# Twelve subtractions of an fp16 split handed from VectorE to GpSimd in a four-layer convolution kernel

## The diff under test

The two calls per stage of `low_after` leave VectorE's list `beside(k)` and go to GpSimd's program, ahead of its `add_grid` for unit 0 of the same branch. The function itself covers both images in one call again. What is computed, its order against the cast and the convolution, and the semaphores stay. GpSimd's part of a 7x7 stage is then: low halves of K = 3, four grids, low halves of K = 5, four grids.

```diff
-LOW_AT = (78, 252)
...
-        def low_after(e, done, images=(0, 1)):
+        def low_after(e, done):
 
-            for s in images:
+            for s in range(2):
                 e.wait_ge(s_hs.sem, s_hs.at(done + 3 + s))
                 tick(e)
                 e.tensor_tensor(hs[:, s, :, :, 1], xin[:, s, :].rearrange("p (a b) -> p a b", a=H), hs[:, s, :, :, 0], ALU.subtract).then_inc(s_hp.sem, 1)
...
                 for c, (gj, unit) in enumerate(blocks):          # gpsimd(e)
+                    if g == 2 and unit == 0:
+                        low_after(e, pr * 10 + 10 + 4 * gj)
                     add_grid(e, gj, unit, q_of(c), ring_of(c)[1])
...
                     if g == 2:                                   # vector(e), beside(k)
-                        for gj, k0 in enumerate(LOW_AT):
-                            if k - k0 in (0, 3) and not final:
-                                low_after(e, pr * 10 + 10 + 4 * gj, ((k - k0) // 3,))
                         if k == 4 * ITEMS1:
                             decide(e, 2, job_of(2))
```

## The computation

```python
def deform_block(x, ow, ob, dw, pw, pb, K):
    pad = K // 2
    offsets = conv2d(x, ow, ob, pad)
    out = deform_depthwise(x, offsets, dw, K, pad)     # bilinear samples at the offsets, times dw
    return conv2d(out, pw, pb, 0)
...
c3, c5, c7 = jnp.split(x, 3, axis=1)
out = jnp.concatenate([out3, out5, out7], axis=1)
return out * se_weight(out, fc1_w, fc2_w)
...
x = x + _L1_conv_ref(_gn(x), ...)      # x: 8 images, 384 channels, 32 x 32 pixels
```

## Baseline

| | |
|---|---|
| median of 3 runs | 5824.16 us (5821.25 to 5831.5) |
| profiled execution, its own time | 5831.5 us |
| its span in the trace | 5829.7 us |
| granted TensorE clock, mean over the span | 0.968 |
| TensorE matmul busy | 5268.3 us, 90% |
| VectorE busy | 4626.7 us, 79% |
| ScalarE busy | 3625.7 us, 62% |
| GpSimd busy | 429.2 us, 7% |

### One profiled run, no edit

How to read it: one execution, slowest core, us unless ns; L and a number is a source line. 1 busy time by engine, 2 the same in 40 slices (tenths; PEclk the granted TensorE clock), 3 DMA queues, 4 the chain that set the end, 5 groups by cost and what they waited for, 6 DMA issues and landing times. The chain is left out here.

```text
span 5829.7 us, 116424 instructions
## 1 busy us (share of the span) xinstructions
PE 5268.3 (90%) x44140; PEld 3684.1 (63%) x44140; DVE 4626.7 (79%) x10443; ACT 3625.7 (62%) x4965; POOL 429.2 (7%) x670
## 2 busy tenths in 40 slices
PE   5999999999996798999989999899998996998898
PEld 2545545545542466887668876688766994554787
DVE  5988888888886689988999888998899993443333
ACT  2767667767765377867777677776777881111332
POOL 2112012012010100001000010000100000000000
PEclk9999999999999899999999999999999998999898
DMA  4212212112211455334553345533464332110998
GB/s 153 68 44 70 60 48 70 59 49 67 62 38 49 130 128 128 96 76 105 139 123 93 73 105 141 126 88 73 105 148 114 88 78 95 63 46 33 216 233 184
DMA packets 198320, 562.42 MB, mean 96 GB/s; under 512 B 64454, under 2 KB 78974, under 8 KB 167344
## 3 DMA queue, kind: packets, MB, share of 16 engines
q1 hardware_dynamic: 173408, 504.14, 34.1%
q0 software_dynamic: 24320, 50.37, 3.5%
HBM read 441.49 MB, written 62.15 MB: 86 GB/s over the span
## 5 line engine op out<-in xcount | busy, mean ns | idle before, releaser
L2471 ACT ACTIVATE b_near_work<-b_near_work,b_near_mcol 128x448 f32<-128x448 f32 (+8 forms) x944 | 538.1, 641 | 724.5 <-DVE b_near_work L2660 255.0
L2746 PE MATMUL b_near_p<-b_near_work,b_near_hkt 64*128 64x196 f32 (+16 forms) x8704 | 666.4, 302 | 101.0 <-DVE b_near_acc L2532 96.2
L2746 PEld LDWEIGHTS b_near_p<-b_near_work,b_near_hkt 64*128 64x128 f32 x8704 | 598.1, 191 | 244.2 <-DVE b_near_work L2660 205.9
L539 ACT ACTIVATE a_ex<-a_p_t 128x1024 f32<-128x1024 f32 x512 | 524.2, 1024 | 362.5 <-PE a_p_t L477 361.3
L614 DVE TENSOR_REDUCE a_nm<-a_p_x 128x1 f16<-128x1024 f32 x512 | 625.9, 1222 | 149.2 <-PE a_p_x L466 142.6
L2475 ACT ACTIVATE b_near_work<-b_near_work,b_near_mrow 128x448 f32<-128x448 f32 (+7 forms) x1344 | 710.1, 608 | 0.0
L2532 DVE SCALAR_TENSOR_TENSOR b_near_acc<-b_near_p,b_near_dwc,b_near_acc 128x323 f32<-128x323 f32 (+14 forms) x1088 | 627.3, 580 | 52.7 <-PE b_near_p L2746 48.1
L2660 DVE TENSOR_TENSOR b_near_work<-b_near_work 128x144 f32<-128x144 f32 (+17 forms) x2176 | 582.2, 308 | 74.2 <-PE b_near_p L2746 42.0
L620 DVE TENSOR_TENSOR a_el<-a_ex,a_eh 128x1024 f16<-128x1024 f32 x512 | 622.4, 1216 | 7.5 <-ACT a_eh L544 6.4
L544 ACT CAST a_eh<-a_ex 128x1024 f16<-128x1024 f32 x512 | 535.9, 1047 | 50.8
L2562 DVE TENSOR_TENSOR b_near_xr<-b_near_work 128x224 f32<-128x224 f32 (+22 forms) x1692 | 481.4, 334 | 0.0
(11 more groups left out here) (260 smaller groups left out, 8471.5 us busy)
## 6 DMA issues: line engine op xcount, KB each, us to landing
b_near_work<-sampling_positions_near SPq DMA_DIRECT2D x272, 512.0 KB, 6.6
b_near_work<-sampling_positions_near SPq DMA_DIRECT2D x400, 256.0 KB, 4.8
d_win<-merged_kernels SPq DMA_DIRECT2D x192, 263.0 KB, 6.8
b_near_xin<-x SPq DMA_DIRECT2D x21, 1024.0 KB, 5.5
a_xr<-in_x SPq DMA_DIRECT2D x12, 1536.0 KB, 6.6
a_xh<-in_x SPq DMA_DIRECT2D x9, 1536.0 KB, 6.7
x<-a_xr SPq DMA_DIRECT2D x9, 1536.0 KB, 5.7
b_near_xr<-x SPq DMA_DIRECT2D x13, 1024.0 KB, 17.0
```

Source lines behind the costliest of these rows:

```text
L2471: last = e.activation(rx[:, u, xo[c]:xo[c + 1]].rearrange("p (a b) -> p a b", a=H), pp[:, b, 1, :].rearrange("p (a b) -> p a b", a=H)[:, : ...
L2746: last = e.matmul(G[:, a0 - top:z0 - top, c0 - left:c1 - left], hkt[64 * s:64 * s + 64, SIDE * cr + cc, :], S[64 * s:64 * s + 64, k % NS, ...
```

## On the chip

The edit cost 0.82% of the run time.

The changed kernel took 5871.77 us (median of 4 runs, 5867.43 to 5877.8) against 5827.83 us for the kernel before: a ratio of 1.0082, 95% interval 1.006 to 1.0102, or 44 us at the medians (a ratio of 1.0075). It is slower, outside the predicted range.

A forecast was written before the change was run, and what follows sets the result against it. It took VectorE and TensorE as both nearly full, VectorE setting the pace around the subtractions. A gain of 7 us of the 14.5 us removed, with GpSimd's later end hidden, went with a forecast of 5817 us, from 5806 to 5828 us.

The forecast's parts named there:

- ends near 2366, so the later end is hidden: After the 7x7 casts: two GpSimd subtractions take 5 us, end near 2366, before the reading convolution starts at 2372.36 us.
- The rival: In three 7x7 stages: contention, each GpSimd subtraction 10 us, TensorE waits 8 us for first pair, 5841 us; slower: 0.08.
- The gain: In the 7x7 stretch: 1.2 us for each of six pairs, 7 us, half of the 14.5 us off VectorE.

## Afterwards

### Why the prediction was wrong

**Outcome and cause.** The prediction was 5817 us, slightly faster; the kernel took 5872, slower by 0.82% (0.6 to 1.0%). The main cause is that GpSimd's subtraction doesn't get under way while VectorE issues its products back to back, so the low half comes only behind a break in VectorE's work, and TensorE stops for it: 5.05 us for the first and 8.8 us for the second pair of each of the three 7x7 stages, 41.7 us in all by the trace, where it had not waited at all. With the subtraction cut to 32 of 1024 columns GpSimd's two operations still lasted 11.47 and 14.04 us instead of 15.68 and 17.79; with a write of the same 1024 columns that reads nothing they took 0.952 us each, and the kernel was 0.27% faster than before.

**The step that failed: "ends near 2366, so the later end is hidden".** The prediction took 1.27 us for 512 values from an operation that ran while VectorE was idle, made 2.5 us of it for 1024, and added two of them to the end of the casts. The size was fair: unhindered, one took 2.11 us. The start was the error. The pair ended 15.7 us after it was issued, against some 5 us foreseen, and the 11.8 us from the end of the casts to the convolution were not enough. Twice that slack would not have been enough for the first pair either: with the same load on GpSimd beside VectorE's full work and nobody waiting for it, the first pair took 30.2 us in each stage and the second 20 to 31.5. That the first pair came through after 15.7 us is partly luck: VectorE paused for 0.46 us, of its own, 0.4 us behind TensorE's stop. In the second pair no such pause came, and VectorE ran on for 4.6 us.

**The rival had the right engine and the wrong price.** The prediction gave contention 10 us for each subtraction, 8 us of waiting in the first pair of each stage only, 5841 us, and small odds. It over-priced the first pair: TensorE waited 5.05 us there. What it left out was larger: the second pair, 8.8 us in each stage, and TensorE's slower work behind the stops. It had the sign in hand: in the kernel before, one GpSimd copy of 128x512 took 5.46 us beside VectorE, and the next, with VectorE idle, 0.61. Read as a slow-down to be scaled by size, that gives a moderate number. It is a hold: the 5.46 us copy starts at 2700.38 us, beside 20 products of VectorE, and ends at 2705.84 us, 0.48 us behind the last of them. The last product, and the same copy with VectorE idle:

```profile
2705.05 0.31 DVE L2562 TENSOR_TENSOR b_near_work<-b_near_work 128x165 f32<-128x165 f32 x1
...
2708.48 0.61 POOL L2021 COPY b_near_room<-b_near_xin 128x512 f32<-128x512 f32 x1
```

VectorE was busy 5.00 of 5.00 and 15.00 of 15.00 us where the change acts, which the prediction took only as proof that relieving it pays; the same figure says that a GpSimd operation put there finds hardly an opening.

The Trainium skill, "SBUF — State Buffer", section "Who interferes with whom", says that a VectorE instruction with two SBUF inputs contends with a GpSimd instruction that reads SBUF, and not with one that only writes it. The trace agrees with both parts: 2.1 to 15.7 us for the subtraction, 0.952 us every time for the write. That page's section "Summary: rules for kernel authors" says that of two such instructions the second to issue blocks until the first finishes; here GpSimd was blocked not for one instruction of VectorE but over a run of them, 33 in 10.1 us, and when GpSimd was in, one VectorE instruction of 0.69 us took 2.08. No run separates the read from the rest of the subtraction; the copy of 5.46 us, which has one input, was held too.

**A loop that makes it worse.** In the second pair TensorE stops for GpSimd, GpSimd can't go on before VectorE stops, and VectorE stops only when TensorE no longer takes its products, 4.6 us later. Then the two subtractions pass in 4.1 us, and TensorE goes on 0.15 us behind them: together the 8.8 us.

**The gain was under-sized.** The prediction counted 7 of the 14.5 us taken off VectorE, as idle time of TensorE. With the write in place of the subtraction the kernel gained 16 us (10 to 22) by its time and 11.5 us by the lengths of the three 7x7 stages in the trace. TensorE's idle time in them fell by 6.9 us (from 27.96 to 21.07). That this agrees with the 7 us is luck, as half was chosen and not read. TensorE's busy time for the same matmuls fell too, by 4.6 us (from 997.97 to 993.33), a term that the prediction put at nothing. The clock can explain part of it: in the kernel before it was at 0.50 for 3.4 us in each of the three stages, with the write in one of them only. The rest is open.

**The sum as it is.** The kernel with the write has VectorE's relief and no hold. Beside it, the changed kernel's TensorE was idle 42.3 us more in the three stages (63.36 against 21.07), nearly all of it the 41.7 us of waits for GpSimd, and busy 12.7 us more (1006.00 against 993.33) with the same matmuls. With the 11.5 us gained, 42.3 + 12.7 - 11.5 = 43.5 us splits up the 43.4 us that those stages are longer than in the kernel before; the measured times differ by 44 us. The half clock behind the stops accounts for the 12.7 us, by an estimate: in six stretches there TensorE was busy 6.67, 3.90, 6.81, 3.79, 6.62 and 3.47 us at a granted clock of 0.50, 0.62, 0.66, 0.50, 0.78 and 0.56, and busy time times what is missing to 1.00 is 12 us. The estimate takes matmuls as bound by the clock. The prediction had no such term.

**What was suspected and is not it.** In the changed kernel ScalarE also waits 20.2 us for sampling positions that SyncE, held up by the same low halves, loads late. With that load moved to a later tap ScalarE's wait behind the second pair is gone and the time is 5871.15 us, as before the move; the 7x7 stages got 3.6 us shorter in all, and that is all that the trace gives back. TensorE's 41.7 us of waits for GpSimd stayed.

### What to carry to other kernels

Before work goes to an idle GpSimd, look at what VectorE does in that stretch: if it issues two-operand SBUF instructions without gaps, a GpSimd operation that reads SBUF takes as long as that run lasts and its own time on top, and a consumer needs slack to the end of VectorE's run, not for the operation's own length. A few GpSimd durations of one shape far above the others (here 5.46 against 0.61 us) are the sign of such a hold. Price it from the length of VectorE's run at the new place, and neither from the median nor from the outlier, which was only as long as VectorE's run happened to be. Check for a loop, too: if VectorE pauses only when the consumer stops, the consumer will stop.

### What the runs showed of the hardware

- A GpSimd subtraction of 128x32 took from 0.239 to 13.84 us, one of 128x1024 from 2.11 to 15.71 us; the shortest ran while VectorE was idle, the longest beside its products. A memset of 128x1024 fp16 took 0.952 us twelve times out of twelve in the same places.
- The hold works in both directions, and unevenly: GpSimd was kept out for a run of VectorE's instructions, VectorE by one GpSimd operation at a time. From the start of VectorE's pause of 0.46 us both GpSimd operations passed within 4.5 us, and VectorE lost 1.4 us on one instruction and 1.9 us on the next four (2.98 us, in the kernel before 1.07).
- Behind a stop of TensorE of 5.05 us, with full work on both sides, the granted clock was down, in three stages out of three (means of 0.50, 0.66 and 0.78 over 7 us). Behind a stop of 0.85 us at the same place, with the subtraction cut to 32 columns, it was at 1.00 over the next 7 us. The Trainium skill, "TensorE: Matmul & The Clock Gate", Part 1, tells of this gate as a state that activity releases, with half rate, 1.2 GHz, as its idle level; 0.50 is that level.
